# Transposing normed rows by DMA instead of TensorE, in an attention and feed-forward layer with a merged instruction order

## The edit

In chunks 0 to 2 the step tr is gone from the order. SyncE waits for each normed tile and issues a transposing transfer from H_bf to the same place in q_all; U1 waits for the four transfers. The last chunk keeps tr. In the merge, `AHEAD`, `CAP`, one `IDLE` and two weights get other values, and the transfer is modelled as 8000 columns from the end of n1.

```diff
-        out += [("tr", 4 * c + t) for t in range(4)]
+        out += [("tr", 4 * c + t) for t in range(4)] * (c == LAST)
...
-AHEAD, CAP = 750, 750
-IDLE = {"ACT": 0.25, "DVE": 0.4, None: 0.0}
-WEIGHT = {"tail": 900, "value": 600, "score": 1200, "maximum": 800, "projection": 400}
+AHEAD, CAP = 500, 1000
+IDLE = {"ACT": 0.3, "DVE": 0.4, None: 0.0}
+WEIGHT = {"tail": 900, "value": 600, "score": 1300, "maximum": 800, "projection": 100}
...
         if k == "u1":
+            if s[1] < LAST:
+                return got(*[("td", 4 * s[1] + t) for t in range(4)])
             return got(("tr", 4 * s[1] + 3))
...
             place(("nb", s[1]), "DVE", end[s], 1900)
+            if s[1] < 4 * LAST:
+                place(("td", s[1]), "SP", end[s], 8000)
...
+    s_td = [sem(f"s_td{i}") for i in range(4)]
...
                     e.wait_ge(s_u1, 16)
-                    e.wait_ge(s_ua, emptied["tr", 4 * c + 3])
+                    if c == LAST:
+                        e.wait_ge(s_ua, emptied["tr", 4 * c + 3])
+                    for t in range(4 * (c < LAST)):
+                        e.wait_ge(s_td[t], 16 * (c + 1))
...
         for c in range(NCH):
+            for t in range(4 * (c < LAST)):
+                tt = 4 * c + t
+                e.wait_ge(s_n1, tt + 1)
+                e.dma_start_transpose(
+                    out=q_all[:, :].rearrange("q (a t) -> q a t", a=8)[:, :, 128 * tt:128 * tt + 128],
+                    in_=H_bf[:, 1024 * t:1024 * t + 1024]).then_inc(s_td[t], 16)
             for g in range(4):
                 if 4 * c + g + 2 < 16:
                     load_w12(4 * c + g + 2)
```

## The program it belongs to

```python
# x: (8, 2048, 1024); 16 heads of 64; feed-forward of rank 256 and width 4096
a = causal_softmax(q @ k.T / 8)      # with exp(a - max), +1e-6 in the sum, +1e-8 and a second normalisation
x = layernorm(x + (a @ v) @ w_proj.T)
P = x @ U1                           # 1024 -> 256
H = gelu(P @ V1 + b1)                # 256 -> 4096
Q = H @ U2                           # 4096 -> 256
x = layernorm(x + Q @ V2 + b2)       # 256 -> 1024
```

## Baseline

| what | value |
|---|---|
| time, median of 3 | 931.98 us (931.62 to 933.57) |
| the profiled execution | 933.3 us, span of its slowest core 931.2 us |
| TensorE busy | 828.0 us, 89% of the span |
| VectorE, ScalarE, GpSimd busy | 557.5, 520.3, 142.5 us |
| chain that ended last | PE 80%, DVE 6%, issue 5%, ACT 4%, DMA 3% |
| granted TensorE clock, slowest core | 0.974 |

### One profiled run, no edit

The page is one execution under the profiler, slowest core; times in us unless marked ns, Lnnn a source line. Parts: engine busy times, 40 slices in busy tenths (PEclk is TensorE's granted clock), DMA queues, the critical chain, the costliest instruction groups (busy, mean ns, idle before and its releaser), DMA issues.

```text
span 931.2 us, 17044 instructions; the slowest of 8 cores (923.8 to 931.2 us)
## 1 busy us (share of the span) xinstructions
PE 828.0 (89%) x5584; PEld 299.7 (32%) x5584; DVE 557.5 (60%) x623; ACT 520.3 (56%) x716; POOL 142.5 (15%) x186
## 2 busy tenths in 40 slices
PE   3999999989999999899988899999899998987781
PEld 1344333433333333232323333323232323323330
DVE  2637555666677656756456686565767565566306
ACT  1332222545565674577786567777557686772461
POOL 3100000110010114510000450000053000005300
PEclk9999999999999999899999999999999999999796
DMA  8999350010000043001112500111330012043022
GB/s 132 169 176 113 45 81 11 2 25 1 1 1 1 2 112 115 1 1 46 46 46 69 158 2 1 47 46 46 119 108 1 2 46 91 1 141 87 1 90 90
DMA packets 9873, 53.01 MB, mean 57 GB/s; under 512 B 1216, under 2 KB 1216, under 8 KB 6720
## 3 DMA queue, kind: packets, MB, share of 16 engines
q0 software_dynamic: 2592, 17.83, 13.3%
q1 hardware_dynamic: 7200, 34.10, 11.4%
HBM read 61.36 MB, written 12.58 MB: 79 GB/s over the span
## 4 chain that ended last, share of the span: by engine, by line
PE 80%; DVE 6%; issue 5%; ACT 4%; DMA 3%; POOL 1%; DVEq 0%; ACTq 0%; POOLq 0%; SPq 0%
PE PU L523 13%; PE AVP L636 9%; PE PU L618 8%; PE PU L507 7%; PE PU L654 6%; PE PU L536 6%; PE AVP L641 6%; PE PU L691 6%; PE PU L622 5%; PE PU L704 4%; ACT pt L900 2%; PE PU L676 2%; DVE mxs L789 2%; PE PU L575 2%; DMA wqk_bf<-wqk 1%
## 5 line engine op out<-in xcount | busy, mean ns | idle before, releaser
L900 ACT ACTIVATE pt<-PU 128x1024 bf16<-128x1024 f32 (+1 forms) x320 | 280.0, 894 | 152.0 <-PE PU L622 145.5
L789 DVE TENSOR_REDUCE mxs<-PU 128x2 f32<-128x1024 f32 x192 | 234.1, 1225 | 137.2 <-PE PU L507 131.4
L978 POOL TENSOR_SCALAR_AFFINE_SELECT pt<-pt 128x256 bf16<-128x256 bf16 x128 | 54.7, 432 | 580.5 <-ACT pt L900 580.5
L523 PE MATMUL PU<-x_bf,wqk_bf 128*128 128x512 bf16 x512 | 122.3, 386 | 16.7 <-DMA wqk_bf<-wqk 16.0
L636 PE MATMUL AVP<-pt,v_all 128*64 128x512 bf16 (+3 forms) x640 | 119.4, 371 | 7.9 <-DVE q_all L824 5.7
L618 PE MATMUL PU<-q_all,k_all 64*128 64x512 bf16 (+3 forms) x640 | 116.1, 358 | 10.7 <-ACT pt L900 4.0
L622 PE MATMUL PU<-negm,c 64*128 64x512 bf16 (+3 forms) x640 | 114.4, 351 | 0.0
L641 PE MATMUL AVP<-pt,ones 128*64 128x512 bf16 (+3 forms) x640 | 112.7, 352 | 0.0
L507 PE MATMUL PU<-k_all,q_all 64*128 64x512 bf16 (+3 forms) x576 | 96.7, 348 | 12.2 <-ACT pt L900 3.4
L941 ACT ACTIVATE H_bf<-PU,b_sb 128x512 bf16<-128x512 f32 x128 | 81.7, 687 | 24.5 <-PE PU L691 23.1
L691 PE MATMUL PU<-P_bf,w 128*128 128x512 bf16 x256 | 71.5, 385 | 9.1 <-DMA w<-w 4.7
(11 more groups left out here) (79 smaller groups left out, 754.6 us busy)
## 6 DMA issues: line engine op xcount, KB each, us to landing
w<-w SPq DMA_DIRECT2D x16, 1024.0 KB, 5.6
xr<-xr SPq DMA_DIRECT2D x16, 512.0 KB, 7.9
out<-xr SPq DMA_DIRECT2D x16, 512.0 KB, 3.0
x_bf<-xc POOLq DMA_DIRECT2D x4, 1024.0 KB, 40.7
wqk_bf<-wqk POOLq DMA_DIRECT2D x8, 512.0 KB, 25.2
w<-w POOLq DMA_DIRECT2D x1, 4096.0 KB, 97.1
wv_bf<-wv POOLq DMA_DIRECT2D x2, 1024.0 KB, 46.4
wp<-wp POOLq DMA_DIRECT2D x1, 2048.0 KB, 15.6
```

The costliest lines, as they stand in the source:

```text
L523: mm = e.matmul(PU[:, lo:lo + 512], wqk_bf[:, o:o + 128], x_bf[:, 4096 * c + 512 * cc:4096 * c + 512 * cc + 512], start=(cc == 0), stop=(c ...
L789: e.reduce_max(partial(p)[:, :, ii, 2 + kc:3 + kc], both(s), axis=AX.X).then_inc(s_ud, 1)
L900: e.activation(pt[n % NPT][:, :].rearrange("q (h w) -> q h w", h=2)[:, :, 0:w], both(s, w), AF.Exp).then_inc(s_ua, 1)
```

## Timing with the edit

Change in run time: -1.4%.

The changed kernel takes 920.46 us (median of 4, 919.87 to 920.53) beside 932.78 us for the kernel before: a ratio of 0.9863, 95% interval 0.9841 to 0.9885. That is about 12 us less, close to twice the forecast of 6.5 us, and inside the range that was forecast.

A forecast was written before the change was run, and what follows sets the result against it. TensorE was taken to bound the kernel where the change acts: 931.98 us less 6.6 of removed steps and 1 of waits, plus 1 of new waits, order zero, gives 925.4; predicted 925.5 us, range 914 to 938.

The forecast's parts named there:

- Twelve transpose steps of 0.55 us on TensorE, so 6.6 us: Chunks 0 to 2: removing twelve transpose steps (96 of 128 matmuls) takes 6.6 us off TensorE and the kernel time.
- TensorE is 89% busy: Where the change acts: TensorE bounds the kernel, busy for 89% of the span, with steps shoulder to shoulder.
- A further 1 us of waits ahead of the steps should go: Before the transpose steps on TensorE: part of 1.4 + 1.2 us idle time goes, counted as 1 us saved.
- The transfers are hidden, as each has over 20 us: Between normed rows and U1, judged from chunk 0: over 20 us of room hides each 256 KB transfer.
- 1 us of new waits from the transfers: The twelve added transposing transfers: expected hidden, with perhaps 1 us of new waits.
- The new order counts as zero, within 6 us: Whole kernel: the new order of the merge counted as zero, spread some 6 us either way.
- The strongest way to lose: slow transfers, or an order that costs as much: Transfers of 12 us stall TensorE before U1 some 5 us per chunk, or order costs likewise: 940 us; slower 0.24.

## Review

### Why the prediction was right in its total and wrong in its terms

The main cause of the measured 12 us is the new order of the work, made for a TensorE without the transposes. With the transposes moved to the DMA engines and the old order kept step for step, the kernel took 930.25 us, 0.9975 of before; with the new order as well it took 920.46 us, 0.9863. So about 2.3 us come from the removal and about 10 us (0.9975 - 0.9863 = 0.0112 of 932 us) from the order.

The 10 us are idle time of TensorE: from the kept order to the new one its idle time fell from 107.8 to 96.3 us, while its busy time stayed at 821 to 822 us. Most of that is waits for the two engines that empty attention's PSUM banks: ScalarE, which makes the exponentials, and VectorE, which makes the row maxima. TensorE waited for these two drains for 28.3 us before, for 34.0 us with the transposes gone and the order kept, and for 25.5 us in the new order: 8.5 of the 11.5 us by which the idle time fell.

The prediction forecast 6.5 us from 6.6 us of removed work, 1 us of removed waits, 1 us of new ones and nothing from the order. That the total lay in its range is in part luck: the removal gave some 4 us less than it counted, and the order, which it counted as nothing, gave 10 us.

Point by point:

- **"Twelve transpose steps of 0.55 us on TensorE, so 6.6 us": the size of the work was right, its worth was not.** With the order kept, TensorE's busy time fell by 7.1 us and the time by 2.3 us, as idle time rose from 103.2 to 107.8 us. The step that failed is the one from "TensorE is 89% busy" to "its time is the kernel's time". The prediction saw TensorE's steps shoulder to shoulder from 395 to 480 us; TensorE was busy there for 78.4 of 85 us, and after the transposes were gone the next steps waited for PSUM banks that ScalarE and VectorE drain. Two attention steps 1.75 us apart around a transpose were still 1.74 us apart without it, with a wait of 1.35 us for VectorE in its place.
- **"A further 1 us of waits ahead of the steps should go": it went the other way.** The waits moved to the next steps and grew: the matmuls for the row maxima alone waited 6.2 us longer for ScalarE and VectorE.
- **"The transfers are hidden, as each has over 20 us": hidden, but not by that room.** They landed in 3.0 to 3.2 us. The 20 us belonged to the old order. In the new one chunk 0's last transfer was issued 5.1 us ahead of U1, the step that reads it. The Trainium skill (DMA: Bandwidth & Descriptors, Rules for kernel authors) advises to issue a transfer early and to wait for it late; the trace agrees, as nothing was lost in chunk 0 with some 2 us to spare, and up to 0.58 us in chunk 1 with none.
- **"1 us of new waits from the transfers": about right.** In chunk 1 U1 sat idle for 0.58 us; three of the six cores with complete records put it down to a transfer, the other three show no cause. No other wait of U1 names one.
- **"The new order counts as zero, within 6 us": mis-sized, at about 10 us.** This term made the total twice the forecast. Nor was a spread of 6 us enough: six other orders of nearly the same work took from 930 to 992 us.
- **"The strongest way to lose: slow transfers, or an order that costs as much": the first did not come about.** The second is real, though not for the order that was chosen.

The split into 2.3 and 10 us holds for this path, the removal first and the order second. With the transposes left on TensorE and the work merged by the new values, the kernel took 972.17 us.

Why the order matters so much: five streams share TensorE, and attention fills PSUM faster than it is drained. A pair of matmuls for the row maxima takes 0.39 us on TensorE, and VectorE's maximum over their result 1.23 us. Other work gives TensorE more per drain: eight matmuls of q and k's projection take 1.9 us (122.3 us for 64 such groups), and ScalarE's copy 0.6 us. So the projection, and with it much of the tail (all that follows attention in a chunk, from output projection to V2, the last matmul step, and the second norm), is filler for the time in which attention waits. That is argued from these lengths; the runs below agree with it where the balance was far off. The changed kernel's order stretches q and k's projection to 315.2 us (281.9 us before), and the last V2 of chunk 2's tail then starts at 819.2 us, just ahead of attention's last value step at 825.1 us. The balance and the time, over all eight kernels:

| transposes; merge values | chunk 2's last V2 starts | last value step starts | time |
|---|---|---|---|
| DMA; new | 819.2 us | 825.1 us | 920.46 us |
| TensorE; old (the kernel before) | 829.2 us | 837.7 us | 932.78 us |
| DMA; old order kept | 828.7 us | 837.2 us | 930.25 us |
| DMA; old | 787.4 us | 839.9 us | 933.15 us |
| DMA; new, projection 200 | 800.5 us | 846.5 us | 944.63 us |
| DMA; new, projection 400 | 802.9 us | 897.8 us | 991.89 us |
| DMA; old, projection 100 | 845.9 us | 797.9 us | 955.62 us |
| TensorE; new | 857.7 us | 828.8 us | 972.17 us |

With the tail late, it stands alone at the end and its own chain is exposed: with the transposes on TensorE and the new values, TensorE was busy for 32 of the 44 us after the last value step. With the tail early, attention is left without filler: with the projection's weight at 400, TensorE did 358 matmuls in the 60 us after the projection had run out, where the changed kernel did 446. The first three rows have nearly the same balance, so it does not explain the 10 us between the kept order and the new one; the shorter waits for attention's drains account for most of them. The projection's weight alone, from 100 to 400 in the changed kernel, moved the time by 71 us. The other values matter as well: with old ones beside a projection weight of 100 the kernel took 955.62 us.

It stays open which moves of steps shortened those waits, and why a tail 46 us early costs 24 us under one set of values, while one 52 us early under another costs about 13 us. The balance gives the direction of the large losses, but no formula for the time. What the transposes on TensorE would cost in the new order, step for step, was not tried; merged anew by the new values they took 972.17 us.

### What to carry to other kernels

A busy TensorE is not a TensorE that sets the pace: before counting removed matmuls as time, look at what the next step in the same stretch waits for, because work that stands in another engine's shadow gives back little. Where a scheduler merges several streams, price a change twice, once with the order kept and once merged anew, and tune its weights again for the new set of steps; neither part need give anything alone. Watch which stream ends first: the large losses here came where the stream with little drain work ended long before, or long after, the one that it fills.

### What the runs showed of the hardware

- A transposing transfer of 256 KB from SBUF to SBUF landed in 3.1 us, about what a plain 512 KB store took (3.3 us). The Trainium skill (Advanced Engine Details and Errata, X-Bar Transpose (TRN2)) states that transposing transfers are as fast as regular ones. These times cannot settle it: the time to landing was alike, but for half the bytes.
- Twelve of them added 22545 - 9873 = 12672 packets, all under 512 B, and the instruction that issues one took 1.23 us on SyncE's queue.
- Where TensorE waited long, its clock was lower as well. With the projection's weight at 400 the granted clock was 0.86 of 2.4 GHz, so partly at the lower of its two levels (1.2 GHz), in the 60 us from 240 us, where TensorE was busy for 44.66 us; the changed kernel had 1.00 there. Over the kernel the same 5488 matmuls were busy for 850.0 us instead of 822.1 us.
